# Token count of the denominators added on VectorE, constant products dropped, last unit's residual in PSUM, new orders

## What was changed

The constant S of the denominators is no longer put into PSUM by products of `ones` and `twos`. `w_v` gets eight more columns of zeros, so that the product with the sums of `h` also starts the eight denominator columns, and VectorE adds S to them in a new instruction, into `den`, before the reciprocal. The residual of the last unit (`x2`) is written into the PSUM tile `p_num` instead of SBUF; its statistics, normalised tiles and last sum read it there. At the start the first two loads of `x` are sent ahead of the identity, and the small constants come earlier between the loads of `x`. The orders of the steps on all engines are new; each is still one fixed order with the same steps, and only the head of the sends and the ends of VectorE's and TensorE's orders are shown here. The rounding of the identity to bf16 on ScalarE goes from near the end to near the start.

```diff
@@ -97,7 +97,7 @@
         conv_w, conv_b = columns[:, 0:TAPS], columns[:, TAPS:TAPS + 1]
         sc, mask = columns[:, TAPS + 1:N_COLUMNS], columns[:, N_COLUMNS:N_COLUMNS + NW]
         w_qk = sb("w_qk", [P, 2, 2, D // 2])
-        w_v = sb("w_v", [P, D])
+        w_v = sb("w_v", [P, NW])
         w_g = sb("w_g", [P, D])
...
@@ -133,8 +133,7 @@
         kvs = sb("kvs", [P, 2, BPU, NW])
         acc = sb("acc", [P, 2, BPU, S])
         outer = sb("outer", [P, 2, BPU, S])
-        ones = sb("ones", [P, P], BF16)
-        twos = sb("twos", [P, TPB * H], BF16)
+        den = sb("den", [P, TPU, H])
         rden = sb("rden", [P, TPU, H])
         t1 = sb("t1", [P, 2, TPU, D])
         t2 = sb("t2", [P, W])
...
@@ -167,6 +166,7 @@
         p_vT = bank[5][:].rearrange("p (j s) -> p j s", j=BPU)
         p_t1T = bank[4]
         p_y = bank[0]
+        x2_end = p_num[:, :, 0:D]
         p_first_hT = [b[:, 0:S] for b in (bank[5], bank[3])]
         p_end_h2T = [b[:, 0:S // 2].bitcast(BF16) for b in (bank[1], bank[0])]
...
@@ -317,20 +318,20 @@
                 half = slice(TPB * j, TPB * (j + 1))
                 sp.dma_start(xs[:, 0, half], x[0][:, half]).then_inc(x_first[j], 16)
 
-            sp.dma_start(ident[:], ident_c).then_inc(ident_in, 16)
             load_first_x(0)
             load_first_x(1)
+            sp.dma_start(ident[:], ident_c).then_inc(ident_in, 16)
+            sp.dma_start(turn_k_narrow[:], turn_k_c).then_inc(turn_k_in, 16)
             load_x(1)
+            sp.dma_start(turn_q[:], turn_q_c).then_inc(turn_q_in, 16)
+            sp.dma_start(columns[:], columns_c).then_inc(c_in, 16)
+            load_x(2)
+            sp.dma_start(w_o[:], w_o_c).then_inc(w_o_in, 16)
             sp.dma_start(ffn_in[:], ffn_c).then_inc(f_in, 16)
-            load_x(2)
-            sp.dma_start(turn_k_narrow[:], turn_k_c).then_inc(turn_k_in, 16)
             load_x(3)
-            sp.dma_start(turn_q[:], turn_q_c).then_inc(turn_q_in, 16)
             load_x(4)
-            sp.dma_start(columns[:], columns_c).then_inc(c_in, 16)
             load_x(5)
             swap_q(0)
-            sp.dma_start(w_o[:], w_o_c).then_inc(w_o_in, 16)
             swap_q(1)
             swap_q(2)
             load_x(6)
...
 
         @block.scalar
         def _(act):
-            act.dma_start(w_v[:], w_v_c).then_inc(w_v_in, 16)
+            act.dma_start(w_v[:, 0:D], w_v_c).then_inc(w_v_in, 16)
             act.dma_start(w_qk[:], w_qk_c).then_inc(w_qk_in, 16)
             act.dma_start(w_g[:], w_g_c).then_inc(w_g_in, 16)
             act.wait_ge(const_set, 1)
...
             nc.gpsimd.memset(minus_half[:], -0.5)
             nc.gpsimd.memset(eps[:], EPS)
-            nc.gpsimd.memset(ones[:], 1.0)
-            nc.gpsimd.memset(twos[:], S / P)
             for n in range(3):
                 nc.gpsimd.memset(ob[:, n, 0, 0:1], 0.0).then_inc(ob_free[n], 16)
+            nc.gpsimd.memset(w_v[:, D:NW], 0.0)
             nc.gpsimd.memset(v[:, :, :, D:NW], 1.0).then_inc(const_set, 1)
             pool.wait_ge(const_set, 1)
...
@@ -959,7 +959,7 @@
                 s, half = LAST % 2, slice(TPB * j, TPB * (j + 1))
                 dve.wait_ge(end_yc_done[j], 1)
                 dve.wait_ge(ob_free[LAST % 3], 16 * (LAST // 3) + 16)
-                nc.vector.tensor_tensor(ob[:, LAST % 3, half], x2[:, LAST % 4, half], yc[:, s, half],
+                nc.vector.tensor_tensor(ob[:, LAST % 3, half], x2_end[:, half], yc[:, s, half],
                                         ALU.add).then_inc(end_ob_done[j], 1)
 
             def quantise_if_wide(u, is_small):
...
@@ -1028,7 +1028,7 @@
                 dve.wait_ge(h2T_in[LAST % 3], h2T_count(LAST - 3))
                 stats = st2[:, s].rearrange("p b (a k) -> p (b a) k", k=3)
                 for t in tiles_of(j):
-                    last = nc.vector.tensor_scalar(h2[:, LAST % 3, t], x2[:, LAST % 4, t], stats[:, t, 1:2],
+                    last = nc.vector.tensor_scalar(h2[:, LAST % 3, t], x2_end[:, t], stats[:, t, 1:2],
                                                    rs2[:, s, t:t + 1], ALU.subtract, ALU.mult)
                 last.then_inc(end_h2_done[j], 1)
 
...
@@ -1092,7 +1092,10 @@
             def invert(u, j=None):
                 part = part_of(j, TPU)
                 dve.wait_ge(num_filled, count_last(u, j=j))
-                nc.vector.reciprocal(rden[:, part], p_num[:, part, D:NW]).then_inc(rden_done, 1)
+                nc.vector.tensor_scalar(den[:, part], p_num[:, part, D:NW], float(S), None,
+                                        ALU.add).then_inc(den_done, 1)
+                dve.wait_ge(den_done, count_last(u, j=j))
+                nc.vector.reciprocal(rden[:, part], den[:, part]).then_inc(rden_done, 1)
 
             def divide(u, j=None):
...
@@ -1124,7 +1127,7 @@
                 dve.wait_ge(proj_filled, count_last(u, j=j))
                 if u >= 4:
                     dve.wait_ge(ob_done, count(u, 4))
-                nc.vector.tensor_tensor(x2[:, u % 4, part], p_proj if j is None else p_end_proj[j],
+                nc.vector.tensor_tensor(x2[:, u % 4] if j is None else x2_end[:, part], p_proj if j is None else p_end_proj[j],
                                         xs[:, u % NX, part], ALU.add).then_inc(x2_done, 1)
 
...
@@ -1133,7 +1136,8 @@
                 if u >= 2:
                     dve.wait_ge(ve2_done, count_last(u, 2))
                 for b in range(BPU) if j is None else (j,):
-                    pair = x2[:, u % 4, TPB * b:TPB * (b + 1)].rearrange("p a d -> p d a")
+                    x2_unit = x2[:, u % 4] if j is None else x2_end
+                    pair = x2_unit[:, TPB * b:TPB * (b + 1)].rearrange("p a d -> p d a")
                     last = nc.vector.bn_stats(st2[:, s, b], pair)
                 last.then_inc(stats2_done, 1)
 
...
-            divide(14)
+            mask_kv(14)
             residual(13)
             stats2(13)
+            invert(14)
+            divide(14)
+            mask_kv(15)
+            conv_tap(15, 0)
             add_lepe(14)
             gate(14)
-            conv_tap(15, 0)
-            mask_kv(15)
             conv_tap(15, 1)
-            residual(14)
             quantise_if_wide(12, is_small)
             conv_tap(15, 2)
+            residual(14)
             stats2(14)
             invert(15, 0)
             divide(15, 0)
             invert(15, 1)
+            quantise_if_wide(13, is_small)
             divide(15, 1)
             add_lepe(15, 0)
-            quantise_if_wide(13, is_small)
             gate(15, 0)
             add_lepe(15, 1)
             gate(15, 1)
@@ -1374,14 +1378,14 @@
             stats2(15, 0)
             residual(15, 1)
             quantise_if_wide(14, is_small)
+            stats2(15, 1)
             recip2(15, 0)
-            stats2(15, 1)
             end_norm2(0)
             recip2(15, 1)
             end_norm2(1)
             end_quantise_if_wide(0, is_small)
+            end_quantise_if_wide(1, is_small)
             end_y(0)
-            end_quantise_if_wide(1, is_small)
             end_yc(0)
             end_fin(0)
...
@@ -1435,7 +1439,7 @@
                     pe.wait_ge(w_v_in, 16)
                 wait_freed(freed)
                 for t in tiles_of(j):
-                    last = nc.tensor.matmul(p_v[:, t], hT[:, u % 3, t * P:(t + 1) * P], w_v[:], start=True, stop=True)
+                    last = nc.tensor.matmul(p_v[:, t], hT[:, u % 3, t * P:(t + 1) * P], w_v[:, 0:D], start=True, stop=True)
                 if j != 0:
                     last.then_inc(v_filled, 1)
 
...
@@ -1473,12 +1477,9 @@
                     pe.wait_ge(w_v_in, 16)
                 wait_freed(freed)
                 for j in range(BPU):
-                    nc.tensor.matmul(p_num[:, TPB * j:TPB * (j + 1), D:NW], ones[:],
-                                     twos[:].rearrange("p (t h) -> p t h", t=TPB), start=True, stop=False)
-                for j in range(BPU):
-                    nc.tensor.matmul(p_num[:, TPB * j:TPB * (j + 1), 0:D],
+                    nc.tensor.matmul(p_num[:, TPB * j:TPB * (j + 1), 0:NW],
                                      hsum[:, u % 3, j:j + 1].to_broadcast([P, P]),
-                                     w_v[:].unsqueeze(1).to_broadcast([P, TPB, D]), start=False, stop=False)
+                                     w_v[:].unsqueeze(1).to_broadcast([P, TPB, NW]), start=True, stop=False)
 
...
+            project_q(15, (hT_done, count_first(15)))
+            transpose_v(14, (tap_done[-1], count(13)))
             project_k(15, (v_done, count(14)))
             transpose_t1(13, (t2_done, count_last(12)))
+            project_g(13, (x2_done, count_last(12)))
             key_value(14, (kvs_done, count(13)))
-            transpose_v(14, (tap_done[-1], count(13)))
-            project_q(15, (hT_done, count_first(15)))
+            ffn(11, is_small, (k_turned_done, count(15)))
             sum_v(14, (t1_done, count_last(13)))
-            project_g(13, (x2_done, count_last(12)))
```

(236 more changed lines are left out.)

280 lines of the change are left out of this document (132 added, 148 removed).

## What the kernel has to compute

```python
# x [32, 256, 128]; B = 32 sequences of S = 256 tokens, D = 128, H = 8 heads of DK = 16
def mala_attn(q, k, v):                      # after rotary position turns of q and k
    kv = einsum('bshd,bshe->bhde', k, v)
    num = einsum('bshd,bhde->bshe', q, kv) * scale + v.sum(axis=1)[:, None]
    den = einsum('bshd,bhd->bsh', q, k.sum(axis=1)) * scale + seq_len
    return num / den[..., None]

h = layernorm(x)
q, k, v, gate = h @ Wq.T, h @ Wk.T, h @ Wv.T, h @ Wg.T
o = mala_attn(q, k, v) + lepe_conv(v, lepe_w, lepe_b)     # depthwise, 5 taps along the sequence
x = x + (o * gate) @ Wo.T
y = fp8_gemm(bf16(layernorm(x)), ffn_kernel, input_scale, kernel_scale)   # 128 x 128
x = x + (bf16(y) + ffn_bias)
```

## Baseline

| What | Value |
|---|---|
| Median of 3 (lowest to highest) | 164.95 us (164.93 to 165.3) |
| Profiled execution, its time and its span | 166.01 us, 164.2 us |
| PE busy | 152.6 us (93%), 1079 instructions |
| PEld (weight load) busy | 125.1 us (76%) |
| DVE busy | 149.8 us (91%), 270 instructions |
| ACT busy | 122.4 us (75%) |
| POOL busy | 132.9 us (81%) |
| Chain that ended last | PE 75%; ACT 6%; POOL 5%; DMA 5%; issue 4%; DVE 3% |
| Store of a unit, issue to landing | 2.4 us |

### One profiled run, no edit

The page is one execution under the profiler, slowest core; times in us unless marked ns, Lnnn a source line. Parts: engine busy times, 40 slices in busy tenths (PEclk is TensorE's granted clock), DMA queues, the critical chain, the costliest instruction groups (busy, mean ns, idle before and its releaser), DMA issues.

```text
span 164.2 us, 3725 instructions
## 1 busy us (share of the span) xinstructions
PE 152.6 (93%) x1079; PEld 125.1 (76%) x1079; DVE 149.8 (91%) x270; ACT 122.4 (75%) x332; POOL 132.9 (81%) x157
## 2 busy tenths in 40 slices
PE   7999999999999899999989999999999999999620
PEld 2487897988879586988969797988888898886400
DVE  0899999989999898999998899999899999999992
ACT  3369875869989487869879998685998577667831
POOL 1086399898788699989999879899999998789970
PEclk9999999999999999999999999999999999999965
DMA  5933222324211407147262414213211703333413
GB/s 145 300 123 80 68 66 52 78 40 116 50 55 32 134 1 188 41 96 190 38 204 55 145 45 133 66 32 89 77 64 36 191 4 96 74 91 125 165 68 128
DMA packets 16391, 15.52 MB, mean 95 GB/s; under 512 B 8944, under 2 KB 10352, under 8 KB 16368
## 3 DMA queue, kind: packets, MB, share of 16 engines
q1 hardware_dynamic: 15936, 14.99, 32.7%
q10 hardware_dynamic: 432, 0.26, 0.5%
HBM read 5.02 MB, written 4.19 MB: 56 GB/s over the span
## 4 chain that ended last, share of the span: by engine, by line
PE 75%; ACT 6%; POOL 5%; DMA 5%; issue 4%; DVE 3%; ACTq 0%; POOLq 0%; DVEq 0%
PE bank L1427 8%; PE bank L1465 8%; PE bank L1438 8%; PE p_num L1487 8%; PE bank L1418 7%; PE p_num L1479 7%; PE bank L1447 7%; PE bank L1506 6%; DMA h2T<-h 5%; PE bank L1455 4%; PE bank L1496 4%; PE bank L1410 4%; PE bank L1394 3%; ACT h L488 2%; PE bank L1548 2%
## 5 line engine op out<-in xcount | busy, mean ns | idle before, releaser
L1078 DVE SCALAR_TENSOR_TENSOR acc<-bank,columns,acc 128x510 f32<-128x510 f32 (+1 forms) x48 | 35.3, 734 | 0.5 <-ACT outer L456 0.3
L426 ACT ACTIVATE h<-xs,nmr,rs 128x128 f32<-128x128 f32 x60 | 24.6, 485 | 2.3 <-POOL nmr L708 2.3
L488 ACT ACTIVATE h<-x,nmr,rs 128x128 bf16<-128x128 f32 x60 | 24.6, 482 | 1.7 <-POOL nmr L719 1.7
L761 POOL TENSOR_TENSOR acc<-acc,outer 128x508 f32<-128x508 f32 x16 | 20.3, 1269 | 5.1 <-DVE acc L1078 5.1
L705 POOL TENSOR_TENSOR rs<-ve,minus_half 128x4 f32<-128x4 f32 x15 | 15.2, 1012 | 9.3 <-ACT ve L417 9.2
L752 POOL TENSOR_TENSOR k<-k_turned 128x512 f32<-128x512 f32 x16 | 20.4, 1273 | 1.9 <-DVE k_turned L1063 1.9
L745 POOL TENSOR_TENSOR qT<-q_turned,q_swapped 128x512 f32<-128x512 f32 x16 | 20.4, 1276 | 0.5 <-DMA q_swapped<-q_turned 0.5
L1063 DVE TENSOR_TENSOR k_turned<-bank,turn_k 128x1024 f32<-128x1024 f32 x16 | 19.5, 1216 | 1.2 <-PE bank L1427 1.0
L1051 DVE TENSOR_TENSOR q_turned<-bank,turn_q 128x1024 f32<-128x1024 f32 x16 | 19.4, 1214 | 0.1
L716 POOL TENSOR_TENSOR rs<-ve,minus_half 128x4 f32<-128x4 f32 x15 | 15.2, 1016 | 4.6 <-ACT ve L479 4.5
L770 POOL TENSOR_TENSOR yc<-yb,ffn_in 128x512 bf16<-128x512 bf16 x15 | 17.3, 1157 | 0.9 <-ACT yb L520 0.9
(11 more groups left out here) (85 smaller groups left out, 339.8 us busy)
## 6 DMA issues: line engine op xcount, KB each, us to landing
q_swapped<-q_turned SPq DMA_DIRECT2D x32, 128.0 KB, 2.3
xs<-in_x_dram SPq DMA_DIRECT2D x15, 256.0 KB, 3.1
out_dram<-ob SPq DMA_DIRECT2D x15, 256.0 KB, 2.4
xs<-in_x_dram SPq DMA_DIRECT2D x2, 128.0 KB, 3.2
turn_q<-in_turn_q_dram SPq DMA_DIRECT2D x1, 256.0 KB, 4.9
out_dram<-ob SPq DMA_DIRECT2D x2, 128.0 KB, 1.7
h2T<-h SPq DMA_TRANSPOSE x14, 2.4
w_qk<-in_w_qk_dram ACTq DMA_DIRECT2D x1, 128.0 KB, 3.4
```

The lines of the kernel that those rows point to most:

```text
L426: last = nc.scalar.activation(h[:, s, t], xs[:, u % NX, t], ACT.Identity, scale=rs1[:, s, t:t + 1], bias=nmr1[:, s, t:t + 1])
L488: last = nc.scalar.activation(h2[:, s3, t], x2[:, u % 4, t], ACT.Identity, scale=rs2[:, s, t:t + 1], bias=nmr2[:, s, t:t + 1])
L1078: nc.vector.scalar_tensor_tensor(out=part, in0=p_vT[:, :, lo + off:hi + off], scalar=conv_w[:, k:k + 1], in1=part, op0=ALU.mult, op1=ALU.a ...
```

## A guess before measuring

The prediction took TensorE and VectorE to share the bound through the body, with a VectorE chain at the end. Its terms, -2.3 + 0.5 + 0.3 - 0.6 = -2.1 us, gave 162.8 us, range 160.9 to 165.0.

## Measured

About level: a run takes 0.44% less time than it did.

| | Kernel before | Whole change |
|---|---|---|
| Median of 20 runs (lowest to highest) | 165.19 us (164.7 to 165.66) | 164.45 us (163.34 to 166.07) |
| Ratio, 95% interval | | 0.9956, 0.9937 to 0.9975 |
| Profiled execution, its time and its span | 166.01 us, 164.2 us | 164.49 us, 162.7 us |

The change takes 0.4% off, 0.74 us by the medians, where 2.1 us were forecast. The profiled execution of the kernel before was 0.8 us longer than its median and that of the changed kernel lies on its median, so the two spans must not be subtracted: 1.5 us of difference between them is twice the gain. Durations and distances within one trace are safe.

A forecast was written before the change was run, and what follows sets the result against it.

The forecast's parts named there:

- The tail: Kernel's end: reading the last residual from PSUM lifts VectorE's wait for GpSimd's adds; 2.75 us off the chain, 2.3 counted.
- The count: Body: 16 more columns, constant products dropped, +0.5 us on TensorE; VectorE's added PSUM read 3.2 us, 0.3 reaching the end.
- The head's sends and the new orders: Loads sent in a new order at the start, steps reordered on the engines: -0.6 us together, uncertain in either direction.
- The strongest way to slower: Body: VectorE takes the whole added read plus a wait, 5.6 us, idle time absorbing 1.2; 167.1 us; slower 0.11.

## Afterwards

### Why the prediction had the sign right and the size wrong

The measured outcome, 165.19 to 164.45 us, is made of these terms: the last unit's residual in PSUM gives 1.2 us, adding the constant S on VectorE instead of by products on TensorE costs 1.1 us and takes nearly all of that back, and the new orders give some 0.8 us. The forecast was -2.1 us, 162.8 us. With the residual in PSUM as the only change the kernel took 163.55 us beside 165.35 (ratio 0.9895, 0.9861 to 0.9928), less than the whole change (0.9956, 0.9937 to 0.9975). No run has the new orders and the residual without the count.

**The tail, forecast at -2.3 us: mechanism right, size off by 1.1 us. This is the step that failed, and most of the missing gain.** The forecast said that VectorE's SBUF-to-SBUF tiles wait for GpSimd's sums and that reading PSUM lifts the wait. It does: two pairs of tiles fell from 1.89 and 2.23 us to 0.73 each. It also said that GpSimd's last sum would hold the end back by 0.45 us only. The trace of the residual in PSUM alone, and that of the whole change, show the time from GpSimd's sum for the last convolution to the end fall from 14.71 to 13.5 us, 1.2 us. VectorE's two pairs take 2.7 us less, but it now comes to the bf16 sum of the bias while GpSimd's last sum runs, and that sum, both of whose inputs lie in SBUF, takes 1.18 us instead of 0.29. With GpSimd's last sum cut to one column a tile, it took 0.29 us again and the stretch 12.57 us, 0.90 less. So 0.9 us of the wait was not removed but met again one step later. The forecast had priced the stores about rightly (from VectorE's last sum to the end it takes 2.65 us instead of 2.09, so they keep some 0.5 us), but not VectorE's own next SBUF read. The Trainium skill, in "SBUF — State Buffer", section "Who interferes with whom", says that VectorE and GpSimd share a pair of SBUF ports held for the whole instruction, wanted by a `tensor_scalar` from SBUF to SBUF in one of its fast modes and also by a VectorE instruction with two SBUF inputs when GpSimd reads SBUF. The numbers here agree on both, the normalised tiles for the first and the bias sum for the second. A VectorE sum of 128x256 with one input in PSUM took 0.41 us while one of GpSimd's sums ran.

**The count, forecast at +0.8 us in all: it measured +1.1, which is luck, as both of its halves were wrong and the errors nearly cancel.** The forecast took 0.5 us for TensorE, where 16 columns more were to cost 0.06 us a unit and the dropped constant products to give back 0.03. The columns cost what was said, 0.05 us: the product's instructions lie 229 ns apart with 272 columns and 216 ns with 256. The constant products were mis-sized. Without them 0.14 us a unit go, as they take 53 ns themselves and hold the second instruction behind them back to 299 ns after the first in every unit. That fits the aside of the forecast, that short products hide weight loads badly, but was not tried on its own. With the columns alone and no addition the kernel was 0.6 us faster (ratio 0.9962), not 0.5 slower. For VectorE the forecast took 0.3 us, nearly all of the addition's 3.2 us vanishing in idle time. With the addition the kernel was 1.1 us slower than before, so the addition costs some 1.7 us. It stands in front of the reciprocal 17 times, at 0.21 to 0.22 us from start to start, 3.7 us in all; nearly half of it reaches the end, not a tenth. VectorE had idle time, 3.68 us from 30 to 130 us without the addition, and still had 3.53 with it: it did not lie where the addition could use it. At which steps the addition is paid was not traced.

**The head's sends and the new orders, forecast at -0.6 us together: measured about -0.8, and only together.** The new sends alone gave nothing (ratio 1.0006): the first statistics start 0.8 to 1.4 us earlier, but the loads of the next two units are sent later, and in the old order VectorE waits for them ahead of the first turned `k`. With the residual, the count and the sends changed but the orders old, the kernel was no faster than before (ratio 1.0007); the whole change was (0.9956). How much of the orders' 0.8 us is the earlier head and how much is in the body was not separated: the first turned `k` starts at 8.03, 8.25 and 8.76 us in three traces with the new sends and orders, and at 8.34 to 8.99 in four with the old ones. The new orders also lose something. They send the store of unit 8 later, and GpSimd waits 2.0 us for it just ahead of the last unit's sums. With that store sent one step earlier the wait was gone and the end came some 0.6 us sooner after VectorE's residual of unit 14, while the ratio was 0.9925 (0.9895 to 0.9954), whose interval overlaps that of the whole change.

**The strongest way to slower**, VectorE taking the whole addition and 4.4 us reaching the end, did not come: some 1.7 us did, and TensorE gave 0.6 back.

### What to carry to other kernels

When a wait for another engine is lifted, follow the freed engine to its next instruction of the same kind and see whether the other engine is still at work there: here the second instruction took up 0.9 of 2.7 us. On an engine that is 96 to 97% busy in the body, do not count idle time as free room: here nearly half of a new short instruction's cost reached the end. A new order of loads was worth nothing here until the order of the steps that wait for them followed it. Price each part of a change alone: here one part alone was faster than all of them together.

### What the hardware showed that was not expected

Between kernels whose code to this point is much the same, the loads of the head landed at times that differ by a microsecond. VectorE's wait for unit 1's load, in the whole change, in the whole change with the store of unit 8 sent earlier, and with the residual, the count and the sends changed but all orders old:

```profile
6.52 0.77 DVE L995 BATCH_NORM_STATS2 st<-xs 128x6 f32<-128x256 f32 x2 [0.64 <-DMA xs<-in_x_dram]
```

```profile
7.57 0.76 DVE L995 BATCH_NORM_STATS2 st<-xs 128x6 f32<-128x256 f32 x2 [1.51 <-DMA xs<-in_x_dram]
```

```profile
7.31 0.76 DVE L995 BATCH_NORM_STATS2 st<-xs 128x6 f32<-128x256 f32 x2 [1.35 <-DMA xs<-in_x_dram]
```

All three send the head's loads in the same order, and the first statistics start within 0.4 us of each other (3.38, 3.55 and 3.17 us). The changed kernel's 20 runs spread over 2.7 us and the 20 of the kernel before beside them over 1.0, but 26 later runs of the kernel before spread over 1.9, so the wider spread may not be the change's. That the head's loads are the reason for any of it was not shown, as only one execution of each kernel has a trace.
